# Two sequences prepared up front and six inside the first attention units, layer weights in two homes, q and k in 8 KB rows

**Profile.** How to read it: one execution, slowest core, us unless ns; L and a number is a source line. 1 busy time by engine, 2 the same in 40 slices (tenths; PEclk the granted TensorE clock), 3 DMA queues, 4 the chain that set the end, 5 groups by cost and what they waited for, 6 DMA issues and landing times.

```text
span 2901.8 us, 89112 instructions
## 1 busy us (share of the span) xinstructions
PE 2590.9 (89%) x35264; PEld 1255.0 (43%) x35264; DVE 2523.8 (87%) x5696; ACT 2466.1 (85%) x6785; POOL 1412.0 (49%) x1526
## 2 busy tenths in 40 slices
PE   3598999999999899998999999999999988888999
PEld 1133444444444344443444444444444443445776
DVE  5799999999999999999999999999999999885333
ACT  1499999999999999999999999999999998982222
POOL 5325555555555555555545555555555545345000
PEclk7699999999999999999999999999999999999999
DMA  5433242332424424333342342423334234210000
GB/s 121 86 37 53 52 59 40 68 60 52 59 40 60 65 53 58 44 61 52 55 66 45 59 54 53 71 44 63 50 55 65 48 47 55 34 43 26 15 15 22
DMA packets 163426, 152.88 MB, mean 53 GB/s; under 512 B 17856, under 2 KB 154816, under 8 KB 162624
## 3 DMA queue, kind: packets, MB, share of 16 engines
q1 hardware_dynamic: 163008, 147.18, 31.3%
HBM read 92.59 MB, written 41.94 MB: 46 GB/s over the span
## 4 chain that ended last, share of the span: by engine, by line
DVE 36%; ACT 33%; PE 20%; issue 8%; POOL 1%; DMA 1%; SPq 1%; DVEq 0%; ACTq 0%; POOLq 0%
ACT ex L741 28%; DVE negmax L605 24%; PE m L868 6%; PE sc L935 5%; PE sc L861 3%; DVE bn L562 3%; ACT relu L786 2%; DVE pt L616 2%; PE mean L878 2%; DVE res L623 1%; DVE mv L553 1%; ACT ew L747 1%; PE m L820 1%; PE m L944 1%; DVE xh L694 1%
## 5 line engine op out<-in xcount | busy, mean ns | idle before, releaser
L741 ACT ACTIVATE ex<-sc,negmax 128x512 f32<-128x512 f32 x3072 | 2089.5, 738 | 85.3 <-DVE negmax L605 79.7
L605 DVE TENSOR_REDUCE negmax<-sc 128x1 f32<-128x512 f32 x3072 | 1942.9, 679 | 114.1 <-PE sc L861 107.3
L861 PE MATMUL sc<-kb,qb 96*32 96x512 bf16 x12288 | 1051.6, 391 | 133.5 <-ACT ex L741 122.1
L878 PE MATMUL mean<-ex,rw 128*32 128x512 f32 x6144 | 802.4, 599 | 4.5 <-issue 4.1
L741 ACT ACTIVATION_READ_ACCUMULATOR ex<-sc,negmax 128x1 f32 x3072 | 791.5, 258 | 0.0
L861 PEld LDWEIGHTS sc<-kb,qb 96*32 96x32 bf16 x12288 | 340.1, 96 | 986.1 <-ACT ex L741 723.8
L445 POOL TENSOR_TENSOR rw<-sel_sb,zinv 128x256 f32<-128x256 f32 x384 | 236.2, 615 | 803.6 <-DVE zinv L611 803.3
L425 POOL TENSOR_TENSOR rstd<-veps,nhalf 128x4 f32<-128x4 f32 x160 | 162.3, 1015 | 240.6 <-DVE veps L557 239.9
L878 PEld LDWEIGHTS mean<-ex,rw 128*32 128x32 f32 x6144 | 199.5, 111 | 181.5 <-issue 108.5
L868 PE MATMUL m<-hc,pt 128*32 128x129 f32 x6144 | 233.6, 298 | 21.6 <-DVE pt L616 21.3
L868 PEld LDWEIGHTS m<-hc,pt 128*32 128x32 f32 x6144 | 187.8, 119 | 84.3 <-DVE pt L616 39.3
(11 more groups left out here) (89 smaller groups left out, 2518.6 us busy)
## 6 DMA issues: line engine op xcount, KB each, us to landing
qb<-qk_split SPq DMA_DIRECT2D x576, 64.0 KB
kb<-qk_split SPq DMA_DIRECT2D x576, 64.0 KB
qk_split<-qp SPq DMA_DIRECT2D x144, 128.0 KB, 1.8
qk_split<-kp SPq DMA_DIRECT2D x144, 128.0 KB, 1.9
hc<-hs SPq DMA_DIRECT2D x48, 256.0 KB, 11.9
xin<-x SPq DMA_DIRECT2D x16, 256.0 KB, 4.5
y_kept<-xin SPq DMA_DIRECT2D x8, 256.0 KB, 11.7
y<-y_kept SPq DMA_DIRECT2D x8, 256.0 KB, 2.6
```

Of the source, the lines that this page charges most:

```text
L605: nc.vector.tensor_reduce(negmax[:, s % RT:s % RT + 1], sc[s % NS][:, :], AX, ALU.max, negate=True) \
L741: nc.scalar.activation(ex[:, s % ET, :], sc[s % NS][:, :], ACT.Exp, bias=negmax[:, c:c + 1], accum_out=zsum[:, c:c + 1]).then_inc(exp_read ...
L861: ins = nc.tensor.matmul(sc[s % NS][h * QS:h * QS + QS, :], qb[t % 2][:, g, h // 2, h % 2, r:r + QS], kb[t % 2][:, g, h // 2, :], start=Tr ...
L878: ins = nc.tensor.matmul(mean[n * QS:(n + 1) * QS, :], rw[:, s % RT, :], ex[:, s % ET, :], start=(g == 0), stop=(g == NG - 1))
```

**Timings so far.**

| | us |
|---|---|
| median of 3 runs (2901.26 to 2904.03) | 2902.49 |
| the profiled execution | 2903.56 |
| its span, first to last instruction | 2901.8 |
| busy: PE, DVE, ACT, POOL | 2590.9, 2523.8, 2466.1, 1412.0 |

**Task.**

```python
def layer(h, p):                       # six times; D, H, F = 6, 16, 512, E = 128, DH = 8
    q = (h @ wq.T + bq_).reshape(bh, sl, H, DH)
    k = (h @ wk.T + bk_).reshape(bh, sl, H, DH)
    scores = jnp.einsum('blhd,bmhd->bhlm', q, k) * inv_sqrt_d
    w_avg = jax.nn.softmax(scores, axis=-1).mean(axis=1)          # mean over the 16 heads
    new_w = jax.nn.softmax(w_avg + rel[None], axis=-1)            # rel is a constant matrix
    sa = jnp.einsum('blm,bme->ble', new_w, h)
    h1 = _ln(h + sa, l1w, l1b)
    h2 = _ln(h1, l2w, l2b)
    ff = jax.nn.relu(h2 @ w1.T + b1_) @ w2.T + b2_
    return (_ln(h2 + ff, l3w, l3b), None)

x = x + layers(_layernorm(x))
n = _layernorm(x)
h = silu(n @ w1.T * s1) * (n @ w2.T * s2)
h = gelu(h @ h1.T * s3); h = gelu(h @ h2.T * s4)
out = x + h @ w3.T * s5
```

**Patch.**

- The start prepares 2 sequences (`PRE`). The normalized tokens overwrite `xin`. POOL clears a whole q buffer at once (`zero`), the first right after the first sequence's reciprocal root, the second after its k split. The loads of units 0 and 1 follow their own sequence's store.
- The other six are prepared in units 0 to 5, two units ahead of their use, by steps that copy the slots of the third norm and the projection, less 107 (`LIKE`, `SHIFT`). Their normalization and the split of q go to POOL.
- The features of q and k are permuted on the host so that the part of one contraction row lies in 8 KB of DRAM. `load_split` is 18 DMAs: for each product one for k (16 partitions, 128 KB) and two for q (8 partitions, 64 KB each).
- The layer weights have two buffers; a layer's are loaded in the unit before its first (`load_layer`, `load_next`).
- The outputs' `y_sb` is `xin`. Nearly every step has a new slot.

```diff
-    "sum_heads": (20, 22, 23, 25, 32, 33, 43, 44, 47, 50, 53, 56, 69, 73, 73, 75),
-    "exp_mean": (24, 43, 56, 74),
-    "transpose_mean": (29, 52, 61, 78),
-    "relative": (38, 51, 61, 78),
-    "attend": (41, 58, 76, 80),
-    "residual": (47, 57, 76, 80),
...
-    "up": (106, 110, 115, 122),
-    "relu": (104, 109, 115, 120),
+    "sum_heads": (20, 22, 24, 26, 34, 35, 42, 44, 47, 49, 54, 57, 69, 70, 72, 74),
+    "exp_mean": (24, 42, 56, 71),
+    "transpose_mean": (29, 51, 60, 77),
+    "relative": (37, 51, 60, 78),
+    "attend": (41, 55, 75, 80),
+    "residual": (42, 55, 75, 80),
...
+    "power": (83, 105, 137),
+    "up": (105, 108, 117, 123),
+    "relu": (104, 108, 116, 121),
+    "apply2": (136, 140),
+    "norm3_turn": (143,),
+    "split_q": (177, 177, 182, 183),
+    "split_k": (177, 177, 184, 184),
...
+PRE = 2
+SHIFT = 107
+LIKE = {"first_stats": "stats2", "first_spread": "spread", "first_power": "power", "first_apply": "apply2",
+        "first_turn": "norm3_turn", "first_out": "norm3_out", "first_token": "norm3_weight", "first_project": "project",
+        "first_queries": "queries", "first_keys": "keys", "first_split_q": "split_q", "first_split_k": "split_k"}
...
+    if step in LIKE:
+        lag, at = divmod(STEP[LIKE[step]][i] - SHIFT, TILES)
+        b = g - lag + PRE
+        return (b,) if at == j and PRE <= b < B else ()
...
-        wqk_sb = sb("wqk_sb", [P, 2, E])
+        wqk_sb = [sb(f"wqk_sb{i}", [P, 2, E]) for i in range(2)]
...
                 for n, (qs, ks) in enumerate(TERMS):
+                    r = 2 * DH * n
+                    sp.dma_start(kb[par][r:r + 2 * DH, :, :, :].rearrange("r g a s -> r (g a s)"),
+                                 qk_dram[b, 3 + ks, :, :].rearrange("(r g) s -> r (g s)", g=2 * NG)).then_inc(qk_loaded[par], 16)
                     for hh in range(2):
-                        r = slice(ROWS * hh + DH * n, ROWS * hh + DH * n + DH)
-                        sp.dma_start(qb[par][r, :, :, hh, :].rearrange("r g a s -> r (g a) s"),
-                                     qk_dram[b, qs, :, :].rearrange("(g h r) s -> h r g s", g=2 * NG, h=2)[hh]) \
+                        sp.dma_start(qb[par][r + DH * hh:r + DH * hh + DH, hh, :, :, :].rearrange("r g a s -> r (g a s)"),
+                                     qk_dram[b, qs, P // 2 * hh:P // 2 * hh + P // 2, :].rearrange("(r g) s -> r (g s)", g=2 * NG)) \
                             .then_inc(qk_loaded[par], 16)
...
+            def first_out(b):
+                sp.wait_ge(xh3t_ready, first_input(b) + 1)
+                sp.wait_ge(first_kept, b + 1)
+                load_x(b + 2 if b + 2 < B else SEQ[LAST_AT[b + 2 - B]], b % 2)
+                sp.wait_ge(q_part, 4 * first_input(b) + 4)
+                sp.wait_ge(k_part, 4 * first_input(b) + 4)
+                store_split(b)
...
             load_x(0, 0)
-            sp.dma_start(wqk_sb[:, :, :], wqk[0]).then_inc(qkw_loaded, 16)
-            sp.dma_start(bqk_sb[:, :], bqk[0]).then_inc(qkw_loaded, 16)
             sp.dma_start(id_sb[:, :], ident).then_inc(ident_loaded, 16)
+            sp.dma_start(wqk_sb[0][:, :, :], wqk[0]).then_inc(qkw_loaded, 16)
+            sp.dma_start(bqk_sb[0][:, :], bqk[0]).then_inc(qkw_loaded, 16)
...
+            for b in range(PRE):
+                first_out(b)
+                sp.wait_ge(filled, 4 + b)
+                load_split(b)
+                load_tokens(b)
 
             for u in range(U + 1):
                 w = u - 1
-                if u in FIRST[1:-1]:
-                    load_rows(FIRST.index(u))
+                if u + 1 in FIRST[1:-1]:
+                    load_layer(FIRST.index(u + 1))
+                    load_next(FIRST.index(u + 1))
+                if u + 2 < B:
+                    first_out(u + 2)
                 if u + 2 < U:
                     load_split(u + 2)
                     load_tokens(u + 2)
...
+            def zero(i):
+                gp.memset(qb[i][:, :, :, :, :].rearrange("r h g a s -> r (h g a s)"), 0.0).then_inc(filled, 1)
...
             power(3, 1)
+            zero(0)
+            power(3, 2)
+            for b in range(PRE):
+                first_token(b)
                 for n in range(4):
-                    split_step(gp, nc.gpsimd, n, kf, kp, k_part, b)
+                    first_split(b, n, kf, kp, kf_ready, k_part)
+                if b == 0:
+                    zero(1)
...
+            for b in range(PRE):
                 for i in range(NT):
+                    first_stats(b, i)
                 spread(3, b + 1, None)
                 dve.wait_ge(rstd_ready[3], b + 1)
                 for i in range(NT):
+                    ins = apply(xin[b], xin[b][:, i, :], 3, i)
+                ins.then_inc(first_ready, 1)
                 dve.wait_ge(q_ready, b + 1)
                 wait_later(dve, q_part, 4 * b)
+                queries(b)
                 wait_later(dve, kept, KEPT * b)
                 dve.wait_ge(qf_ready, b + 1)
                 for n in range(4):
                     split_step(dve, nc.vector, n, qf, qp, q_part, b)
```

More of the change, by code:

```diff
@@ L202, in build @@
         frow_sb = sb("frow_sb", [P, E])
-        y_sb = [sb(f"y{i}", [P, NT, E]) for i in range(2)]
+        y_sb = xin
         sc = [ctx.enter_context(nc.psum_tensor(f"sc{i}", [P, S], f32)) for i in range(NS)]
@@ L217, in build @@
         x_loaded = [sem(f"x_loaded{i}") for i in range(2)]
[L218 to L221, removed]
+        row_loaded = [sem(f"row_loaded{i}") for i in range(2)]
+        layer_loaded = [sem(f"layer_loaded{i}") for i in range(2)]
+        next_loaded = [sem(f"next_loaded{i}") for i in range(2)]
         net_loaded = sem("net_loaded")
@@ L241, in build @@
         rstd_ready = [sem(f"rstd_ready{i}") for i in range(4)]
-        centered = [sem(f"centered{i}") for i in range(3)]
+        centered = [sem(f"centered{i}") for i in range(4)]
+        first_ready, first_kept = sem("first_ready"), sem("first_kept")
         xh_ready = [sem(f"xh_ready{i}") for i in range(4)]
@@ L314, in load_tokens @@
                 wait_later(sp, res_ready, (t - 1) * NT)
-                sp.wait_ge(h3_ready, SEQ[t] + 1 if FORMER[t] is None else B + FORMER[t] + 1)
+                if FORMER[t] is None:
+                    sp.wait_ge(first_kept, SEQ[t] + 1)
+                else:
+                    sp.wait_ge(h3_ready, FORMER[t] + 1)
                 sp.dma_start(hc[par][:, :, 0:E], hs[:, SEQ[t], :, :]).then_inc(hc_loaded[par], 16)
[L318 to L321, removed]
@@ L333, in load_layer @@
[L333 to L341 removed]
+                n, i, past = LAYER[FIRST[r]], r % 2, FIRST[r - 1] if r > 1 else 0
@@ new lines, in load_layer @@
+                wait_later(sp, h2_ready, past)
+                sp.dma_start(row[i][:, :, :], rows[n:n + 1, 0:5, :].to_broadcast([P, 5, E])).then_inc(row_loaded[i], 16)
+                if past:
+                    sp.wait_ge(down_ready, past * NT)
+                    sp.wait_ge(ht_ready, late_input(past - 1) + 1)
+                    sp.wait_ge(h3_ready, past)
+                sp.dma_start(w1_sb[i][:, :], w1t[n, :, :]).then_inc(layer_loaded[i], 16)
+                sp.dma_start(w2_sb[i][:, :, :], w2t[n, :, :, :]).then_inc(layer_loaded[i], 16)
@@ new lines, in load_layer @@
+                sp.dma_start(col[i][:, :], cols[n, :, :]).then_inc(layer_loaded[i], 16)
+                sp.dma_start(row3[i][:, :, :], rows[n:n + 1, 5:7, :].to_broadcast([P, 2, E])).then_inc(layer_loaded[i], 16)
+            def load_next(r):
+                n = LAYER[FIRST[r]] + 1
+                if n < D:
+                    if r > 0:
+                        done = first_input(B - 1) if r == 1 else late_input(FIRST[r - 1] - 1)
+                        sp.wait_ge(kf_ready, done + 1)
+                        sp.wait_ge(qf_ready, done + 1)
+                    sp.dma_start(wqk_sb[n % 2][:, :, :], wqk[n, :, :, :]).then_inc(next_loaded[n % 2], 16)
+                    sp.dma_start(bqk_sb[n % 2][:, :], bqk[n, :, :]).then_inc(next_loaded[n % 2], 16)
@@ L841, in m0_read @@
             def m0_read():
+                once("qf", qf_ready, PRE)
                 once("pt", pt_ready, put["turned"])
@@ L845, in m1_read @@
             def m1_read():
+                assert put["down"] % NT == 0
                 once("h2t", h2t_ready, put["in2"])
@@ L874, in sum_heads @@
                 if g == 0:
+                    once("kf", kf_ready, PRE)
                     once("ew", ew_ready, t * NT + i)
@@ L910, in down, with project @@
                 for c in range(CH):
-                    ins = quarters(dst, relu[:, c, i * P:i * P + P], w2_sb[:, c, :], c == 0, c == CH - 1)
+                    ins = quarters(dst, relu[:, c, i * P:i * P + P], w2_sb[RUN[t] % 2][:, c, :], c == 0, c == CH - 1)
                 ins.then_inc(down_ready, 1)
                 put["down"] += 1
+            def project(n, a, done, name):
+                once("ht", ht_ready, n + 1)
+                m1_read()
```

(2 more changed lines are left out.)

325 lines of the change are left out of this document (155 added, 170 removed).

**Predicted.** Three engines were taken as near full in settled units (at most 1.7 us to give), the start as mostly waiting. 2903.6 - 54 + 17 - 8 - 5 = 2853.6, at the median 2852.5; forecast 2852, range 2812 to 2885 (own range 2835 to 2870).

**Effect.** New time over old: 0.973, so faster.

| | before | after |
|---|---|---|
| median of 4 runs, us | 2901.88 | 2826.21 |
| lowest to highest | 2899.9 to 2904.03 | 2821.68 to 2828.8 |
| the profiled execution; its span | 2903.56; 2901.8 | 2826.93; 2824.8 |

The ratio is 0.973, with an interval of 0.9707 to 0.9753.

What follows compares the result with a forecast made beforehand.

Steps and rivals of the forecast that it cites:

- The new start: Before the first score maximum: two sequences up front bring it at 56.5 us against 110.65, 54 us less.
- The cover: At the start: the second sequence's DVE and POOL work ends near 45 us, inside the load of unit 0.
- Six sequences in units 0 to 5: Units 0 to 5: preparing the other sequences there adds 2.8 us a unit, +17; bounds 8 and 37.
- The new slots: Units 6 to 47: earlier first relative and up(0) save 0.2 us a unit, -8; bounds -47 and +71.
- the first rival: Settled units: the slots pay fully, every unit reaches 50.17 us, -47 in place of -8, 2813; chance 0.14.
- my own sign: Settled units: forecast at 51.1 us; the prediction is wrong if one leaves 50.2 to 52.3.
- The rows of 8 KB: Settled units: loads of 19 rather than 25 us remove a quarter of some 20 us of stalls, -5.
- item 6: At the start: the load of unit 0 takes 18.7 us, the unknown term; bounds 25 and 6.
- The layer weights: At layer starts: two homes and loading a unit early change nothing, zero, either way within 2 us.
- the freer start: At the start: memset doesn't hold the applies, or load nears its issue time; -12 to -20, 2836; chance 0.10.
- the slower case: Round slot 41: first up ahead of score tile 42 runs ACT and DVE dry; +71, 2931; chance 0.03.
- The filled units drag: Units 2 to 6: POOL's splits make PE late, load keeps 25 us; +18 and +6, 2876; chance 0.16.

Runs made afterwards that it cites:

- e2: The changed kernel with the old slot table, the six sequences' steps at the old slots less 107: 2932.33 us, ratio 1.0064.
- e7: The changed kernel with the old slot table but the new slots of split_q and split_k: 3066.53 us in one run.
- f4: The changed kernel with each layer's weights loaded in the layer's first unit, still into two homes: 2823.79 us in one run.
- f5: The changed kernel with only the first 128 bytes of each row in q and k loads from unit 8 on: 2803.43 us in one run.
- f1: The changed kernel with only POOL's first clear moved ahead of the first reciprocal root: 2819.03 us in one run.
- f2: The changed kernel with POOL's first clear ahead of the first root, and the first token copy and k split ahead of the second: 2817.91 us, ratio 0.9687.
- g2: The kernel before with the score matmuls of tiles 35 to 39 issued twice, 20 matmuls more a unit: 2873.14 us, ratio 0.9866.
- f3: The changed kernel with q and k loaded as before, 24 DMAs of 64 KB in 1 KB rows: 2824.01 us, ratio 0.971.
- e1: The kernel before with the whole new slot table and nothing else: 2875.49 us, ratio 0.9879.
- e3: The kernel before with two slots changed, first relative 38 to 37 and first up 106 to 105: 2898.59 us in one run.
- e6: The kernel before with the new slots of eight steps alone, transposes to down: 2902.15 us in one run.

**Why the prediction was right, and where it was not.**

- **The new start**, -54: -54.6, and by the steps it was worked out from. The applies are held for 7.49 us behind a memset of 6.92 (7.2 forecast); q ends at 21.19 and k at 22.84 (21.1, 22.7); POOL's second root, at 25.05, holds the k split, and the store goes at 30.41 (31.9). The load takes 20.7 us from its first issue to the first score (18.7). The earlier store and the longer load cancel, which is luck: with the same start the load takes 19.6 to 19.8 us in e2, e7, f4 and f5. The core moved 119 GB/s from 36 to 56 us where I had named some 80; the load's own 1.5 MB in 20.7 us are 76. The cover held: the second sequence's split ends at 42.5 us (45), and its load is issued from 58.48 on (58). By bytes and partitions the Trainium skill ("SBUF — State Buffer", section "Door 1: The DMA port swizzle") came to an estimate of 21.7; the 20.7 lies between it and mine. f1 and f2 show the two holds one by one.
- **Six sequences in units 0 to 5**, +17: +11.2. Units 2 to 5 take 53.0, 1.7 above the old settled unit and 2.85 above the new one, which is the 2.8 of the forecast against the wrong ground: the settled unit got faster under them. The reason that I gave, the engines' sums, bears out for ACT (1.55 us more work and 1.2 more waiting in unit 3); the size was a choice between bounds. e2 shows that this price is one of the slots too: with the old ones it is 73 (374.8 less 301.7).
- **The new slots**, -8: this is the step that failed. "I take half of that tile, -0.2 us for each of units 6 to 47: -8" should have been -1.13 for each of units 6 to 41, -40.7, and nothing in units 42 to 47. The price stood in my bound ("units of the same work stand at 50.17, so -1.1 a unit") and in the first rival, and I gave that 0.14, because I looked in the order of PE's work for what makes a 50.17 unit. The cause stood one column further in the rows that I had chosen: 1.00 against 0.97. g2 shows that no move of a step is needed for it. By my own sign, a settled unit that leaves 50.2 to 52.3, the 50.17 says that this term was wrong; that the time is still inside the range is owed to the part of the first rival's gain that the range took in.
- **The rows of 8 KB**, -5 in the settled units: the stalls went from 13.9 to 15.3, and f3 has fewer of them with the old rows. The gain of the new loads is in the start, where it was part of item 6.
- **The layer weights**, 0: f4 agrees.
- Of the rivals, the freer start and the slower case did not come. "The filled units drag" is what e2 shows, at 61.9 us in place of its 18. The first rival's size came in units 6 to 41, and by another mechanism; 2813 would have needed units 42 to 47 to gain as well and the stalls to fall, and nearly all of those units still lose the clock in every kernel.

**What to carry to other kernels.**

Where units of the same work have two lengths, read the granted clock of each before looking for a wait: a wait that follows a slow stretch can be an effect of it. This loop, which lost TensorE's clock once a round, got it back by a little more work for PE in that place, and changes of order took or gave it (e1, e2, e3, e6), so such a term needs a range of its own. And an order of steps that is tuned for one load of the queues is not neutral for another: judge a moved step together with the slots it moves into.

**What the runs showed of the hardware.**

- TensorE's clock fell to 1.2 GHz once in a 51 us unit, after stretches in which PE was busy 1.47 of 2 us, with no idle piece over 0.8 us, and cost the unit 1.1 us. Twenty matmuls more a unit gave it back. In the changed kernel a stretch with 1.27 of 2 did not bring it down.
- A POOL memset of 6.92 us on 96 partitions holds DVE's fp32 normalization for its whole length (7.49 against 1.12 us); DVE's statistics beside it take 0.87 us as ever.
- Loads of q and k that no engine waits for cost nearly 16 us in units 6 to 41, by stalls of PE in which the profile often shows no wait but for its own issue (2.7 us in unit 27).
